# Mixing matrices of four of eight groups fetched by index, in an adaptive feed-forward kernel

**Profiler page.** The page is one execution under the profiler, slowest core; times in us unless marked ns, Lnnn a source line. Parts: engine busy times, 40 slices in busy tenths (PEclk is TensorE's granted clock), DMA queues, the critical chain, the costliest instruction groups (busy, mean ns, idle before and its releaser), DMA issues.

```text
span 242.2 us, 2926 instructions
## 1 busy us (share of the span) xinstructions
PE 237.7 (98%) x1096; PEld 198.6 (82%) x1096; DVE 177.3 (73%) x214; ACT 135.7 (56%) x188; POOL 1.2 (0%) x5
## 2 busy tenths in 40 slices
PE   8999999999999999999999999999999999999994
PEld 8988888888888788888888888888888888888883
DVE  3989969989889789799999995796863452523053
ACT  5199978698999969985565641541423131322000
POOL 1000000000000000000000000000000000000000
PEclk9999999999999999999999999999999999999999
DMA  6999900467279846636522202020220660000044
GB/s 188 407 410 407 352 16 5 173 190 263 84 279 348 330 165 200 206 121 246 168 97 87 88 0 89 8 78 0 87 89 0 195 239 3 0 0 0 0 176 173
DMA packets 12190, 36.11 MB, mean 149 GB/s; under 512 B 1296, under 2 KB 1808, under 8 KB 12176
## 3 DMA queue, kind: packets, MB, share of 16 engines
q1 hardware_dynamic: 12176, 35.92, 42.2%
HBM read 33.82 MB, written 2.10 MB: 148 GB/s over the span
## 4 chain that ended last, share of the span: by engine, by line
PE 92%; DVE 3%; ACT 3%; DMA 1%; issue 0%; SPq 0%; DVEq 0%
PE psum L450 15%; PE psum L454 14%; PE psum L452 14%; PE psum L545 10%; PE psum L546 10%; PE psum L544 10%; PE psum L383 3%; PE psum L385 3%; PE psum L384 3%; DVE scratch L1061 2%; PE psum L410 2%; PE psum L430 2%; PE psum L411 2%; PE psum L431 2%; PE psum L432 2%; ACT y_high L616 1%
## 5 line engine op out<-in xcount | busy, mean ns | idle before, releaser
L544 PE MATMUL psum<-w_high,y_high 128*128 128x512 f32 x112 | 43.6, 389 | 0.0
L545 PE MATMUL psum<-w_low,y_high 128*128 128x512 f32 x112 | 43.6, 389 | 0.0
L546 PE MATMUL psum<-w_high,y_low 128*128 128x512 f32 x112 | 43.6, 389 | 0.0
L1030 DVE TENSOR_TENSOR y_low<-hidden,y_high 128x1024 fp32r<-128x1024 f32 x14 | 17.0, 1223 | 25.5 <-ACT y_high L740 25.3
L450 PE MATMUL psum<-y_high,w_high 128*128 128x512 f32 x88 | 34.4, 391 | 0.0
L740 ACT CAST y_high<-hidden 128x1024 fp32r<-128x1024 f32 x14 | 14.7, 1055 | 35.0 <-PE psum L546 35.0
L452 PE MATMUL psum<-y_low,w_high 128*128 128x512 f32 x88 | 34.3, 390 | 0.0
L454 PE MATMUL psum<-y_high,w_low 128*128 128x512 f32 x88 | 34.2, 389 | 0.0
L450 PE MATMUL psum<-y_high,plain_w_high 128*128 128x512 f32 x66 | 25.8, 391 | 0.0
L454 PE MATMUL psum<-y_high,plain_w_low 128*128 128x512 f32 x66 | 25.7, 389 | 0.0
L452 PE MATMUL psum<-y_low,plain_w_high 128*128 128x512 f32 x66 | 25.7, 389 | 0.0
(11 more groups left out here) (99 smaller groups left out, 412.0 us busy)
## 6 DMA issues: line engine op xcount, KB each, us to landing
ring<-in_m SPq DMA_DIRECT2D x34, 512.0 KB, 4.6
ring<-in_w SPq DMA_DIRECT2D x9, 512.0 KB, 3.8
hidden<-in_w SPq DMA_DIRECT2D x6, 512.0 KB, 13.3
scratch<-in_w SPq DMA_DIRECT2D x5, 512.0 KB, 3.7
hidden<-in_x SPq DMA_DIRECT2D x2, 1024.0 KB, 7.0
scratch<-in_x SPq DMA_DIRECT2D x1, 2048.0 KB, 9.8
out<-scratch SPq DMA_DIRECT2D x8, 256.0 KB, 2.0
hidden<-in_cond_w SPq DMA_DIRECT2D x1, 256.0 KB, 2.8
```

The lines of the kernel that those rows point to most:

```text
L544: nc.tensor.matmul(dst, h_high, w_high[:, w_set, m], start=start, stop=False)
L545: nc.tensor.matmul(dst, h_high, w_low[:, w_set, m], start=False, stop=False)
L546: return nc.tensor.matmul(dst, h_low, w_high[:, w_set, m], start=False, stop=stop)
L1030: nc.vector.tensor_tensor(h_part(y_low, u), hidden_of(u).rearrange("p (h t) -> p h t", h=2), h_part(y_high, u).bitcast(F32), ALU.subtract)\
```

**Starting point.**

| | us |
|---|---|
| profiled execution / its span | 243.93 / 242.2 |
| TensorE busy | 237.7 (98%) |
| VectorE / ScalarE busy | 177.3 / 135.7 |
| VectorE selection (L1061), mean of one: 128x1024 / 128x512 / 128x256 / 128x128 | 1.308 / 0.740 / 0.452 / 0.306 |
| cast of one group of y on ScalarE (L616), mean in the first 17 us | 0.597 |
| waits of TensorE in all | 1.1 for the first operand, 0.3 ahead of the base product |
| DMA, 6 to 18 us | 401 to 414 GB/s |

**Reference program.**

```python
W = weights[condition]                        # one 32x32 matrix of 16 for each of 32 batches
y = einsum('bct,bcd->bdt', x, W)              # x: 32 x 32 x 512 f32
W1, W2, W3 = (m + mean(abs(w - m)) * sign(w - m) for each pair w, m)   # 1792 x 512
h = silu(y @ W1.T) * (y @ W3.T)
return x + h @ W2.T
```

**Patch.** Groups 0, 1, 6 and 7 get their matrices by an indirect DMA from GpSimd, one gather each of 128 rows of 128 bytes, by a row index (partition times 16 plus the index) that VectorE computes. Only groups 2 to 5 are chosen on VectorE, at once. The blocks of all groups are placed by a predicated copy on VectorE with a mask of the own batch; ScalarE places none. x comes in four transfers, each with its semaphore. In the first tile the products with y's low parts come after the two with its high part, and in the first half of y the copy to SBUF comes first and the low part is computed from it. The mean stands ahead of the first half of unit 1's sign product. The warm-up has 16 matmuls for 26, and the first `t_add`, `absorb` and `signs` stand later.

```diff
-    WARM_UP = 26
+    FETCHED = (0, 1, 6, 7)
+    CHOSEN = slice(2, 6)
+    WARM_UP = 16
@@ sync
-            for i in range(2):
-                g = slice(i * HG, (i + 1) * HG)
+            for i in range(4):
+                g = slice(2 * i, 2 * i + 2)
                 sp.dma_start(x_in[:, g, :], x_dram[:, g, :]).then_inc(x_loaded[i], 16)
@@ gpsimd
+            nc.gpsimd.iota(first_row[:], pattern=[[0, GROUPS]], base=0, channel_multiplier=CANDIDATES)\
+              .then_inc(first_row_ready, 1)
             nc.gpsimd.memset(mix_diag, 0.0).then_inc(diag_zeroed, 1)
+            nc.gpsimd.memset(own_batch[:], 0).then_inc(own_zeroed, 1)
+            pool.wait_ge(diag_zeroed, 1)
+            pool.wait_ge(own_zeroed, 1)
+            for b in range(PER_GROUP):
+                nc.gpsimd.memset(own_batch[b * C:(b + 1) * C, b:b + 1], 1).then_inc(own_ready, 1)
+            pool.wait_ge(own_ready, PER_GROUP)
+            pool.wait_ge(row_ready, 1)
+            matrices = cond_w.rearrange("p s d -> (p s) d")
+            for i, g in enumerate(FETCHED):
+                nc.gpsimd.indirect_dma_start(fetched[:, i, :], None, matrices,
+                                             bass.IndirectOffsetOnAxis(ap=row[:, g:g + 1], axis=0))\
+                  .then_inc(mix_fetched[i], 16)
@@ tensor
-                pe.wait_ge(even_placed, (g // HG + 1) * PER_GROUP // 2)
-                pe.wait_ge(odd_placed, (g // HG + 1) * PER_GROUP // 2)
-                pe.wait_ge(x_loaded[g // HG], 16)
+                pe.wait_ge(mix_placed, g + 1 if g < 2 else 3 if g < 6 else g - 2)
+                pe.wait_ge(x_loaded[g // 2], 16)
@@ early_sign
                     else:
+                        if half == 0:
+                            mean(gate, CHUNKS)
                         pe.wait_ge(early_base_read, half + 1)
-                        if half == 1:
-                            mean(gate, CHUNKS)
@@ scalar
-            for half in range(2):
-                n = CANDIDATES // 2
-                nc.scalar.copy(left[half], choices[:, 0:n, :].unsqueeze(2).to_broadcast([P, n, HG, C]))\
-                  .then_inc(left_copied, 1)
-            act.wait_ge(diag_zeroed, 1)
-            for half in range(2):
-                odd_blocks(half)
-
-            for g in range(HG):
+            n = CANDIDATES // 2
+            nc.scalar.copy(left, choices[:, 0:n, :].unsqueeze(2).to_broadcast([P, n, HG, C])).then_inc(left_copied, 1)
+
+            y_group(0)
+            y_group(1)
+            y_copy(0)
+            early_high(0)
+            y_group(2)
+            y_group(3)
+            y_copy(2)
+            for g in range(HG, GROUPS):
                 y_group(g)
@@ vector
+            def place(groups, matrices):
+
+                n = groups.stop - groups.start
+                nc.vector.copy_predicated(
+                    mix_diag[:, groups, :].rearrange("p g (b d) -> p g b d", b=PER_GROUP),
+                    own_batch[:].unsqueeze(1).unsqueeze(3).to_broadcast([P, n, PER_GROUP, C]),
+                    matrices.unsqueeze(2).to_broadcast([P, n, PER_GROUP, C])).then_inc(mix_placed, 1)
...
-            for half in range(2):
-                pick_mix(half)
+            pick_level(0)
+            pick_level(1)
+            place_fetched(0)
+            pick_level(2)
+            place_fetched(1)
+            pick_level(3)
+            dve.wait_ge(mix_chosen, BITS)
+            place(CHOSEN, left[:, 0, :, :])
+            place_fetched(2)
+            place_fetched(3)
...
-                if c == 4:
-                    t_add(0)
-
-
-            absorb(0)
+
+            t_add(0)
+
             coefficient(gate, CHUNKS)
```

More of the change, by code:

```diff
@@ L91, in adaln_ffn @@
         rest = sb("rest", [P, BITS, GROUPS], I32)
+        own_batch = sb("own_batch", [P, PER_GROUP], I32)
+        first_row = sb("first_row", [P, GROUPS], I32)
+        row = sb("row", [P, GROUPS], I32)
+        fetched = sb("fetched", [P, len(FETCHED), C], F32)
         at = 0
@@ L101, in adaln_ffn @@
         T_AT = at
+        at += CANDIDATES * C
+        LEFT = CANDIDATES // 2 * HG * C
+        left = hidden[:, at:at + LEFT].rearrange("p (s g d) -> p s g d", s=CANDIDATES // 2, g=HG)
         w1_diff = hidden[:, TILES * (TOKENS - UNIT):]
[L103 to L108, removed]
+        assert T_AT + 3 * PAIR <= TILES * (TOKENS - UNIT) + 2 * PAIR and at + LEFT <= TILES * (TOKENS - UNIT)
         early_sign_of = [buf[:].rearrange("p s n -> p (s n)")[:, 0:UNIT] for buf in (plain_w_high, plain_w_low)]
@@ L136, in adaln_ffn @@
         diag_zeroed = sem("diag_zeroed")
-        x_loaded = [sem(f"x_loaded{i}") for i in range(2)]
+        x_loaded = [sem(f"x_loaded{i}") for i in range(4)]
+        m1_first_in = sem("m1_first_in")
         w1_in = [sem(f"w1_in{c}") for c in range(CHUNKS)]
@@ L146, in adaln_ffn @@
         mix_chosen = sem("mix_chosen")
-        even_placed = sem("even_placed")
-        odd_placed = sem("odd_placed")
+        own_zeroed = sem("own_zeroed")
+        own_ready = sem("own_ready")
+        first_row_ready = sem("first_row_ready")
+        row_ready = sem("row_ready")
+        mix_fetched = [sem(f"mix_fetched{i}") for i in range(len(FETCHED))]
+        mix_placed = sem("mix_placed")
         const_ready = sem("const_ready")
@@ L284, in _ @@
                 s = chunk(c)
-                sp.dma_start(ring[:, s], m1_flat[:, s]).then_inc(w1_in[c], 16)
+                sp.dma_start(ring[:, s], m1_flat[:, s]).then_inc(m1_first_in if c == 0 else w1_in[c], 16)
                 sp.dma_start(w1_diff[:, s], w1_flat[:, s]).then_inc(w1_in[c], 16)
@@ L391, in early_base @@
                 for half in range(2):
-                    pe.wait_ge(y_low_ready, (half + 1) * HG)
-                    pe.wait_ge(y_copied, 1 if u == 0 else 3)
-                    whole(psum[:, BASE_BANKS[u] + half, :], 0, u * UNIT, half).then_inc(early_base_summed, 1)
+                    pe.wait_ge(y_high_ready, (half + 1) * HG)
+                    pe.wait_ge(y_copied, 1 if u == 0 else 3)
+                    dst = psum[:, BASE_BANKS[u] + half, :]
+                    for k in range(KT):
+                        n = slice(u * UNIT + k * P, u * UNIT + (k + 1) * P)
+                        b = half * KT + k
+                        nc.tensor.matmul(dst, w_high[:, 0, n], y_high[:, b, :], start=(k == 0), stop=False)
+                        nc.tensor.matmul(dst, w_low[:, 0, n], y_high[:, b, :], start=False, stop=False)
+                    pe.wait_ge(y_low_ready, (half + 1) * HG)
+                    for k in range(KT):
+                        n = slice(u * UNIT + k * P, u * UNIT + (k + 1) * P)
+                        last = nc.tensor.matmul(dst, w_high[:, 0, n], y_low[:, half * KT + k, :], start=False,
+                                                stop=(k == KT - 1))
+                    last.then_inc(early_base_summed, 1)
             def early_sign(u):
@@ L619, in y_copy @@
             def y_copy(g):
-                act.wait_ge(y_low_ready, g + 2)
+                if g < HG:
+                    act.wait_ge(y_summed, g + 2)
+                else:
+                    act.wait_ge(y_low_ready, g + 2)
                 half, i = g // HG, g % HG
@@ L634, in early_high @@
             def early_high(u):
-                act.wait_ge(w1_in[0], 32)
+                act.wait_ge(m1_first_in, 16)
                 nc.scalar.copy(w_high[:, 0, u * UNIT:(u + 1) * UNIT], ring[:, u * UNIT:(u + 1) * UNIT])\
@@ L741, in hidden_high @@
                   .then_inc(h_high_ready, 1)
[L743 to L748, removed]
             act.wait_ge(const_ready, 1)
@@ L753, in _ @@
             act.wait_ge(choices_in, 16)
-            for half in range(2):
-                n = CANDIDATES // 2
-                nc.scalar.copy(left[half], choices[:, 0:n, :].unsqueeze(2).to_broadcast([P, n, HG, C]))\
-                  .then_inc(left_copied, 1)
-            act.wait_ge(diag_zeroed, 1)
-            for half in range(2):
-                odd_blocks(half)
-            for g in range(HG):
-                y_group(g)
[L764 to L769, removed]
+            n = CANDIDATES // 2
[8 more added lines that the diff above has]
+            for g in range(HG, GROUPS):
+                y_group(g)
             early_high(1)
-            y_copy(2)
+            y_copy(4)
+            y_copy(6)
             early_signs(0)
@@ L775, in _ @@
             w1_abs(1)
-            y_copy(4)
-            y_copy(6)
             early_read(0)
@@ L780, in _ @@
                 w1_abs(c)
+            w1_signs(1)
             early_read(1)
-            w1_signs(1)
-            signs(0)
             act.wait_ge(first_full_ready, 1)
@@ L794, in _ @@
             plain_high(2)
+            signs(0)
             t_high(0, T1)
@@ L865, in y_group @@
             def y_group(g):
-                dve.wait_ge(y_high_ready, g + 1)
                 half, t = g // HG, slice(g % HG * P, (g % HG + 1) * P)
-                nc.vector.tensor_tensor(y_low[:, half * KT:(half + 1) * KT, t],
```

(49 more changed lines are left out.)

**Predicted.** TensorE was taken to bound the kernel, streaming almost without wait from 16.93 us. Starting 1.7 us earlier, less about 0.7 for gathers, gave about 1.0 us gained: 243.0 us, range 242.3 to 244.5.

**After the run.** New time over old: 1.0082, so slower.

The changed kernel takes 246.02 us (median of 12 runs, 244.15 to 247.40) against 244.02 us before (12 runs, 243.83 to 244.37). The ratio is 1.0082, 95% interval 1.0056 to 1.0109: slower by 2.0 us, where 1.0 us of gain was forecast.

| mean granted clock | runs | us |
|---|---|---|
| 1.000 | 2 | 244.15, 244.50 |
| 0.991 to 0.993 | 6 | 245.54 to 246.08 |
| 0.985 | 4 | 247.06 to 247.40 |

The account below looks back on a forecast made before the run.

Parts of the forecast that it names:

- a gather "0.5 to 1 us late": Index fetches on GpSimd beside saturated DMA engines: the second comes 0.5 to 1 us late, about 0.7 us off the gain.
- strongest way to the other side: Gathers land after 10 us, TensorE idles, perhaps at lower clock; stream begins 1 us later, 245.0 us; chance of slower 0.18.
- What set the start of the stream before: Eight groups of y products on TensorE, 7.31 us back to back from 9.37, set the stream's start at 16.93.
- The sum without late fetches: Choosing ends about 9.5 us, six groups of 0.91 us remain: 15.0; stream begins near 15.2, 1.7 us earlier.
- the mean of w1 would stall: Before unit 1's sign product: last partial sum stays at 30.20, so shift over 1.3 us becomes a stall.
- ScalarE keeps up: Start of the kernel: ScalarE, whose placements vanish, keeps up with the earlier stream; no time was set for it.
- The stage behind the coefficient: After the coefficient: t_add and the delayed first absorb fit in the time that the earlier mean frees.

**Why the prediction was wrong.**

**Direction and size.** 243.0 us was forecast, within 242.3 to 244.5; 246.02 us was measured, against 244.02 before. The main cause is the lateness of the gathers and what it does to TensorE's clock. The first gather, issued at 3.44 us, was waited for until 9.97, TensorE stood idle for 3.63 us behind its shortened warm-up, and its clock then fell to 1.2 GHz, so that the y products (the eight groups of small matmuls with the mixing matrices) took 9.04 us for 7.31. With 28 warm-up matmuls in place of 16 and nothing else changed, the kernel took 244.35 us at full clock: some 1.7 of the 2.0 us are the clock, and the rest is the late start.

**The step that failed: a gather "0.5 to 1 us late".** The prediction took 0.7 us off its gain for late gathers. By its sum group 0 would be placed after 7.3 us; it was placed at 9.97, after 2.85 us of waiting on VectorE. The price was a guess with no row under it. Beside busy DMA engines a gather took 5.5 us from issue to landing, and 2.3 us with x, w1 and m1 held back. With one plain transfer of fixed matrices in place of the gathers group 0 was placed at 7.11 us, and the stream of large products behind the y products began at 14.65. With the gathers and the longer warm-up, so at full clock too, it began at 17.96. So the term was 3.3 us and not 0.7, and the clock came on top.

**The clock.** The prediction named this course as its strongest way to the other side: gathers landing after 10 us, an idle TensorE, perhaps the lower clock, 245.0 us. That is what happened, a microsecond dearer: the stream began 2.2 us later than before (19.13 for 16.93) and not 1. It carried only 0.18 of the chance. The mean clock was below full in 10 of 12 runs: two runs at full clock took 244.15 and 244.50 us, six with a mean of 0.991 to 0.993 took 245.5 to 246.1, four with 0.985 took 247.1 to 247.4. A loss that depends on the run is what makes the interval so wide.

**What set the start of the stream before.** The prediction said that the start of the y products and their own length did. With 16 warm-up matmuls for 26 in the kernel before, they began at 8.75 us and not at 9.37, but the stream at 16.77 and not at 16.93, and the time stayed at 243.98 us. What held it was ScalarE, which placed matrices of the second half, waiting for them 2.77 us, before it could cast y. This step was wrong; that the stream began earlier once the matrices came in time (14.65, below) was no merit of it, since the change also took those placements from ScalarE. The short warm-up was not wrong in itself: the hole of 1.51 us there left the clock full.

**The sum without late fetches: near on the start, not on the gain.** It gave 15.2 us for the beginning of the stream; with the plain transfer it was 14.65. The prediction warned that beyond 1.3 us of shift the mean of w1 would stall, because its last partial sum, ready at 30.2 us, hangs on a transfer and would not move. It moved to 30.7 us, both with the gathers and with the plain transfer. The stall did come, 0.45 us, but it was the smaller part: of 2.28 us of earlier start 0.7 were kept in the profiled run and 0.1 in the median. The larger loss, 0.86 us in the first base product (the first unit of w1's first tile, with m1), was in no term of the sum. The prediction said that ScalarE keeps up; in that run ScalarE waited 1.91 us for the first piece of m1, and the casts of y stood behind it. Leaving out 1.5 MB of w1's transfers as well made the early start worth 2.3 us (241.69 us), with the first piece of m1 0.84 us earlier and no wait at the mean, while the same omission did nothing for the kernel before (244.06 us). So the arrival of w1 and m1 takes back the early start, and even with gathers in time this change would have gained next to nothing here.

**The stage behind the coefficient.** That the delayed subtraction of the first staged pair and the later sums would fit was right: from the beginning of the stream to the end the kernels before and after take 225.3 and 225.2 us, and the early stream with less of w1 to wait for 225.3 (239.9 - 14.59).

**What to carry to other kernels.**

Price a small fetch on the critical path by what the DMA engines are doing while it is in flight, not by its bytes. A plain transfer issued ahead of the large loads was in time here; holding the large loads back for the gathers was no way out, at 250.84 us in the one run. When a warm-up is shortened, make sure that what it bridges really ends earlier: behind a hole of 3.63 us TensorE ran some 3.4 us at half of its clock, behind one of 1.51 us none. An earlier start of a stream is worth only what the next arrival of data leaves of it; a run with fewer bytes to wait for shows that bound, if the kernel before is run with the same omission.

**What the runs showed of the hardware.**

- Four gathers of 128 rows of 128 bytes: 0.94 to 1.10 us each on GpSimd with 0.30 us between them, and 2.3 us from issue to landing with x, w1 and m1 held back, 5.5 us (up to 6.5) beside them.
- The granted clock fell to 0.50 after 3.63 us without a matmul, though matmuls were running again for over a microsecond when it did, and stayed there for some 3.4 us of full work. After holes of 0.77, 0.95 and 1.51 us it stayed at 1.00. With x held back TensorE stood idle for 5.94 us (to 13.12); there the clock fell within the hole, with 0.65 as the mean of 9 to 10 us, and was 0.50 until 16 us.
- The clock column is no proof of full speed at the start: in the kernel before it reads 1.00 from 3 to 6 us, where 16 matmuls were recorded, as many as at 0.50 in the changed kernel from 12 to 15 us, against 29 from 12 to 15 us in the kernel before.
- The transfers do not start equally fast in every execution: from 4 to 8 us they ran at 390 GB/s in the profile of the kernel before, at 356 in that of the same kernel with the short warm-up and at 265 in that with the plain transfer. Where it was 356, a piece of w1 and the first of m3 came about 1 us later (24.97 for 23.90 and 32.78 for 31.75), TensorE waited 0.57 us behind the coefficient and the run took 244.57 us. That this is what divides the times of that kernel into two groups (243.85 to 244.00 and 244.57 to 244.70) rests on this one profile of the slower group.
